# A recommendation tower in slabs: the second slab's ids load ahead of the weights, and the first two tiles' gather indices load together

### Which function is being tuned?

```python
e = jnp.stack([tbl_0[ids[:, 0]], ..., tbl_25[ids[:, 25]]], axis=1)
combined = jnp.concatenate([dense_features[:, None, :], e], axis=1)
interactions = jnp.einsum('bfd,bgd->bfg', combined, combined)
iu, ju = jnp.triu_indices(27, k=1)
z = jnp.concatenate([dense_features, interactions[:, iu, ju]], axis=1)
h = jnp.concatenate([z, dense_features], axis=1)
h = jnp.maximum(h @ W_top1 + b_top1, 0.0)     # 607 x 512
h = jnp.maximum(h @ W_top2 + b_top2, 0.0)     # 512 x 256
y = h @ W_top3                                # 256 x 1
```

### What was edited?

The first index load brings both tiles of the first slab instead of one, and the load of all the others stands behind the nine tables. The second slab's one-hot ids are loaded before the dense layers' weights instead of after them. In the first slab, ScalarE converts the second slab's ids after the first slab's lookups: the first part before it empties the first tile's products, the other two after. The later slabs keep their order.

```diff
-            sp.dma_start(idx[:, 0, :], ids[0:TILE, :]).then_inc(idx_loaded, 16)
+            sp.dma_start(idx[:, 0:SLAB_TILES, :], ids[0:SLAB, :].rearrange("(n p) f -> p n f", p=TILE)).then_inc(idx_loaded, 16)
             load_hot_ids(FIRST, 0)
             load_table(sp, 0)
             load_hot_ids(FIRST, 1)
             load_table(sp, 2)
             load_hot_ids(FIRST, 2)
-            sp.dma_start(idx[:, 1:, :], ids[TILE:, :].rearrange("(n p) f -> p n f", p=TILE)).then_inc(later_idx_loaded, 16)
             load_table(sp, 4)
             load_dense(FIRST)
             load_table(sp, 6)
             load_table(sp, 8)
+            sp.dma_start(idx[:, SLAB_TILES:, :], ids[SLAB:, :].rearrange("(n p) f -> p n f", p=TILE)).then_inc(later_idx_loaded, 16)
+            for part in range(len(ID_PARTS)):
+                load_hot_ids(later(FIRST, 1), part)
             sp.dma_start(w1p.rearrange("p (c n) -> p c n", c=PAIR_CHUNKS),
...
             sp.dma_start(columns[:, :], unit_columns).then_inc(columns_loaded, 16)
-            for part in range(len(ID_PARTS)):
-                load_hot_ids(later(FIRST, 1), part)
             for n in range(SLABS):
...
                 if tile == 0:
                     pool.wait_ge(idx_loaded, 16)
-                elif tile == 1:
+                elif tile == SLAB_TILES:
                     pool.wait_ge(later_idx_loaded, 16)
...
-                        if not is_last(slab):
+                        if not (is_first(slab) or is_last(slab)):
                             for part, when in enumerate((1, 3, 4)):
                                 if t == when:
                                     make_hot_rows(later(slab, 1), part)
+                if is_first(slab):
+                    make_hot_rows(later(slab, 1), 0)
                 mlp_of_previous(0)
...
                 gram_evacuate(slab, 0)
                 if is_first(slab):
+                    for part in range(1, len(ID_PARTS)):
+                        make_hot_rows(later(slab, 1), part)
                     act.wait_ge(w1p_loaded, 16)
```

### Where does the old version spend its time?

The page is one execution under the profiler, slowest core; times in us unless marked ns, Lnnn a source line. Parts: engine busy times, 40 slices in busy tenths (PEclk is TensorE's granted clock), DMA queues, the critical chain, the costliest instruction groups (busy, mean ns, idle before and its releaser), DMA issues.

```text
span 390.3 us, 8841 instructions
## 1 busy us (share of the span) xinstructions
PE 357.8 (92%) x3125; PEld 350.8 (90%) x3125; DVE 193.2 (50%) x518; ACT 162.5 (42%) x300; POOL 273.6 (70%) x279
## 2 busy tenths in 40 slices
PE   0665979999999989999999999999999999999987
PEld 0564979999999989999999989999999989999986
DVE  0497634775257541774257541774257541762113
ACT  2454474245523634355423634355423634235412
POOL 4777777777777777777777777777777777777000
PEclk9989798999999999999999999999999999999999
DMA  7999231642253423532253323532252123524030
GB/s 191 252 262 272 63 109 43 149 99 75 67 134 88 97 64 83 139 94 54 67 125 98 96 66 85 137 90 58 67 126 83 47 67 86 126 53 86 8 72 3
DMA packets 46283, 38.85 MB, mean 100 GB/s; under 512 B 32766, under 2 KB 39158, under 8 KB 46266
## 3 DMA queue, kind: packets, MB, share of 16 engines
q1 hardware_dynamic: 35418, 18.45, 19.4%
q0 software_dynamic: 8704, 17.84, 18.2%
q10 hardware_dynamic: 2144, 2.34, 2.3%
HBM read 33.06 MB, written 5.55 MB: 99 GB/s over the span
## 4 chain that ended last, share of the span: by engine, by line
POOL 52%; issue 17%; PE 17%; SPq 6%; DMA 6%; ACT 1%; DVE 0%; ACTq 0%; POOLq 0%
POOL rows L408 52%; PE lookup L696 6%; SPq L291 5%; PE gram L731 5%; DMA hot_ids<-ids 3%; PE lookup L712 2%; DMA pair_products<-stage 1%; DMA inter<-pair_products 1%; PE mlp L755 1%; PE mlp L756 1%; PE mlp L757 1%; DMA rows<-tbl,idx 1%; PE mlp L826 0%; SPq L335 0%; PE lookup L833 0%
## 5 line engine op out<-in xcount | busy, mean ns | idle before, releaser
L408 POOL DMA_INDIRECT rows<-tbl,idx x272 | 272.8, 1003 | 85.9 <-issue 82.3
L696 PE MATMUL lookup<-hot,table_high 125*128 125x256 f32 x576 | 148.0, 296 | 16.7 <-DVE table_low L575 13.1
L570 DVE TENSOR_SCALAR hot<-hot_rows 128x512 fp32r<-128x512 f16 (+1 forms) x320 | 109.5, 409 | 106.8 <-PE lookup L696 97.5
L696 PE MATMUL lookup<-hot,table_low 125*128 125x256 f32 x576 | 144.6, 289 | 0.0
L696 PEld LDWEIGHTS lookup<-hot,table_high 125*128 125x128 f32 x576 | 114.3, 198 | 18.5 <-issue 13.0
L696 PEld LDWEIGHTS lookup<-hot,table_low 125*128 125x128 f32 x576 | 114.3, 198 | 0.0
L731 PE MATMUL gram<-emb 128*104 128x104 f32 x1024 | 98.1, 257 | 1.1 <-ACT emb L279 0.6
L731 PEld LDWEIGHTS gram<-emb 128*104 128x104 f32 x1024 | 96.9, 174 | 1.6 <-issue 1.6
L472 ACT COPY stage<-gram 104x416 f32<-104x416 f32 x128 | 64.8, 506 | 33.4 <-PE gram L731 33.0
L279 ACT COPY emb<-lookup 128x512 f32<-128x512 f32 (+1 forms) x40 | 21.8, 544 | 104.1 <-PE lookup L696 97.0
L712 PE MATMUL lookup<-ident,rows 128*128 128x128 f32 x272 | 39.6, 277 | 10.8 <-ACT emb L282 9.0
(11 more groups left out here) (77 smaller groups left out, 277.6 us busy)
## 6 DMA issues: line engine op xcount, KB each, us to landing
pair_products<-stage SPq DMA_DIRECT2D x28, 169.0 KB
rows<-tbl,idx POOLq DMA_INDIRECT x272, 2.6
raw<-tbl SPq DMA_DIRECT2D x5, 448.0 KB
hot_ids<-ids SPq DMA_DIRECT2D x8, 256.0 KB
inter<-pair_products SPq DMA_DIRECT2D x16, 117.0 KB
raw<-tbl ACTq DMA_DIRECT2D x4, 448.0 KB
hot_ids<-ids SPq DMA_DIRECT2D x8, 192.0 KB, 3.3
hot_ids<-ids SPq DMA_DIRECT2D x8, 128.0 KB, 3.4
```

The source lines that it names most:

```text
L408: nc.gpsimd.indirect_dma_start(rows[h][:, n * EMBED:(n + 1) * EMBED], None, tables[f], bass.IndirectOffsetOnAxis(idx[:, tile, f:f + 1], ax ...
L570: nc.vector.tensor_scalar(hot[:, k, 0:n, :], hot_rows[:, first:first + n, :], float(k), None, ALU.is_equal).then_inc(hot_made, 1)
L696: last = nc.tensor.matmul(lookup[fill % LOOKUP_BANKS][:, n * SLAB:(n + 1) * SLAB], part[t][:, k * EMBED:(k + 1) * EMBED], hot[0:ROW_PARTS, ...
```

### How long did it take before?

| | |
|---|---|
| median of 3 runs | 392.0 us (391.42 to 393.82) |
| profiled execution | 392.11 us |
| its span | 390.3 us |
| TensorE matmuls busy | 357.8 us (92%) |
| VectorE busy | 193.2 us (50%) |
| ScalarE busy | 162.5 us (42%) |
| GpSimd (POOL) busy | 273.6 us (70%) |
| mean granted TensorE clock | 0.981 |

### What was expected?

The prediction took POOL's indirect gathers to bound the kernel: 392.0 - 0 (earlier ids) + 0.3 (later first index load), rounded to 392.2 us, between 390.2 and 393.8 us 8 times in 10.

### What happened to the run time?

The edit hardly moved the run time (+0.34%).

The changed kernel takes 393.93 us in the median of 20 runs (392.34 to 395.62), the kernel before 392.45 us beside it (390.84 to 395.68). The ratio is 1.0034, with a 95% interval of 1.0017 to 1.0050: about 1.3 us slower. The profiled execution took 394.21 us, with a span of 392.4 us.

What follows compares the result with a forecast made beforehand.

Steps and rivals of the forecast that it cites:

- POOL's gathers set the pace; the span is start, gathers and tail.: Middle of the kernel: 272 gathers on POOL set the pace; span 390.3 us is 4.9 start, 354.5 gathers, 31 tail.
- The earlier ids give TensorE some 5 us that come to nothing.: First slab: with ids ahead of weights TensorE is some 5 us earlier, but next gathers start no earlier; gain 0.
- The lead is spent one slab or two later.: After the first slab: TensorE spends its some 5 us lead waiting for gathered rows, one slab or two later.
- The index load lands 0.3 us later, a tenth of its wait.: Start of POOL's path: first index load, twice the bytes, lands 0.3 us later, a tenth of its 3.3 us.
- The sum, 392.0 + 0.3: Whole kernel: 392.0 - 0 + 0.3, rounded in the prediction to 392.2 us.
- the stated range: Whole kernel's time: between 390.2 and 393.8 us, 8 times in 10.
- The other loads' new order shifts the early gathers by up to a microsecond.: Slow early gathers: the other loads' new order shifts them by up to a microsecond either way.
- The strongest way to the other side: First slab holds one gather released by a TensorE transpose; 5.74 us come off, about 386.3 us; over 1% faster: chance 0.13.

Runs made afterwards that it cites:

- the six variants: Follow-up kernels: ids early alone, two tiles' indices alone, changed packed, four tiles alone, changed with two loads, before with index load issued later; 1.0004 to 1.0229 of before.

### Why was the prediction right in its path and short in one term?

The main cause of the measured 1.3 us: the first index load of the changed kernel brings two tiles' indices in 256 pieces (runs of consecutive bytes) instead of 128 and lands 4.6 us after its issue instead of 3.2 us. All 272 gathers run in one unbroken row on POOL behind it, and their start, 6.3 us instead of 4.9 us, is carried to the end. With only the index loads changed and the ids left late, the kernel was as slow (1.0038 of before, 1.0013 to 1.0064). With the whole change but the same 26 KB laid out in 128 pieces, the first gather started at 4.5 us and the time was that of before (1.0004, 0.9979 to 1.0030). Each of the two intervals is wide; the 24 runs of variants with early ids and an early first gather average 391.87 us, the 24 runs with only the index loads changed 393.09 us, 1.2 us apart (0.6 to 1.8).

Point by point:

- *POOL's gathers set the pace; the span is start, gathers and tail.* Right. In the changed kernel the gathers run from 6.3 to 361.6 us, with no wait but for the first indices, and the tail is 30.8 us, before 30.9 us. But the margin is thin, and TensorE's small wait for rows (1.7 us in all) doesn't show by itself that POOL holds it: the chain of waits leaves the gathers at 314.3 us (before) and 316.6 us (changed; in the six variants anywhere from 272.8 to 353.3 us), and in the two kernels from there TensorE's work and the last slab's transfers set the end, 76.0 and 75.8 us later. So a faster POOL alone would soon meet TensorE; no run here has one. When the unchanged first load was issued behind a table, the first gather started 7.6 us later and the kernel took 400.96 us, 8.8 us more: a delay at the head of this path was paid in full.
- *The earlier ids give TensorE some 5 us that come to nothing.* Right in size and in outcome. The first tile's pairwise products started at 42.95 us instead of 48.24 us. Waits on ScalarE's copies fell from 9.0 to 2.7 us and waits on gathered rows rose from 1.7 to 9.6 us. With the ids early and the index loads as before, the products started 6.0 us earlier and the time stood at 1.0008 of before (0.9979 to 1.0037).
- *The lead is spent one slab or two later.* In the changed kernel most of it went sooner, still in the first slab: a wait of 3.89 us for the second tile's rows, behind which its products started only 1.75 us earlier. There the rows themselves came later. With the ids early and the index loads as before, the lead was 6.0 and 3.3 us at the two tiles of the first slab, 2.4 us at the next tile, and gone at the one after it, one slab later as forecast.
- *The index load lands 0.3 us later, a tenth of its wait.* This is the term that was mis-sized: it measured 1.4 us (the wait rose from 3.3 to 4.7 us). The forecast scaled the wait by the doubled bytes as if nearly all of it were fixed. The bytes turned out to cost nothing that can be seen, as the load of the same 26 KB in 128 pieces landed after 2.9 us, and the step came with the additional pieces. The sum, 392.0 + 0.3, is 392.3 us (it was written as 392.2 us); with 1.4 us it is 393.4 us. Measured were 393.93 us, 0.13 us above the upper end of the stated range, beside 392.45 us for the kernel before: from that start the sum with 1.4 us gives 393.85 us.
- *The other loads' new order shifts the early gathers by up to a microsecond.* Seen early, and not at the end. With the ids and loads moved, the 18th gather started 23.8 to 25.2 us after the first (four profiles), without the move 23.0 to 23.7 us (three), some 1.0 us apart in the mean. From the first gather to the last the two groups overlap (353.5 to 355.8 us and 353.4 to 354.5 us), and the times show no cost of it: 391.87 us in the mean with the early ids and an early first gather, 391.86 us for the kernel before in the same series.
- *The strongest way to the other side, that one gather really waits for a TensorE transpose, and that ScalarE's wait of 5.74 us for ids then comes off the whole.* It didn't happen. The gather that the trace of the kernel before marks as released by a transpose, at 45.94 us, is the 14th of the second tile, and the program has a wait only ahead of a tile's first. The transpose had ended just then. Idle time of 0.3 us beside 270 issue gaps of the same 0.3 us is no wait.

What stays open is why 256 pieces land later. It isn't the bytes (26 KB in 128 pieces: 2.9 us), not a price for each piece (512 pieces: 4.7 us), and not the form of the one load: two loads of one tile each had landed by 5.38 us, the one load by 5.36 us, and of the two only the second was late (4.2 us after its issue, the first 3.3 us). The records of single pieces point to ScalarE's first table, which loads at the same time: from 2.75 to 3.75 us it takes 94% of the DMA engines' time in the changed kernel, and 102 index pieces pass beside 83 of its pieces of 4 KB. In the kernel before, 109 of the 128 pieces were through by 2.75 us. In the changed kernel 73 of 256 were, and of the load of 512 some 240 passed in the 0.5 us after 3.75 us, so both ended at nearly the same time (4.5 and 4.4 us), shortly after the burst. This fits the step between 128 and 256 pieces and its absence up to 512, but no run took the table's load away, so it is argued and not shown.

The Trainium skill, "DMA: Bandwidth & Descriptors", section "Anatomy of one DMA — SWDGE (gpsimd) path", gives about 2.0 us fixed and then bytes at 436 GB/s, by which 13 KB more would be 0.03 us, an estimate from that page, whose fit is for loads issued by GpSimd. For loads issued by SyncE the runs agree on the bytes, with 2.9 us for 26 KB in 128 pieces against 3.2 us for 13 KB, but the 1.4 us between 128 and 256 pieces are no term of that fit. The section "Bandwidth" of the same page of the Trainium skill, also measured on loads issued by GpSimd, says of transfers under 64 KB that they are "descriptor-dominated". The runs agree in part: the same 26 KB took 2.9 us in 128 pieces and 4.6 us in 256, but 512 pieces took 4.7 us.

### What carries over to other kernels?

Find the engine whose instructions run in one row from its first wait to the end, and look at the load it waits for first: what was added to that load's landing was paid in full here, while a lead given to an engine that waits for that row's results was handed back. Put only what the first step needs into the first load, or lay it out so that the number of pieces doesn't grow; both were no slower here than the kernel before. And where the length of that row varies by over 2 us from one profile to the next, read the start of the row in the profile and the effect in the times of many runs.

### What did the runs show of the hardware that was not expected?

The landing time of a small load at the start followed neither its bytes nor a price for each piece: 128 pieces of 104 B took 3.2 us, 128 of 208 B 2.9 us, 256 of 104 B 4.6 us (4.5 us in a second kernel with that load), 512 of 104 B 4.7 us.

While another queue's table, in pieces of 4 KB, took 94% of the DMA engines' time for 1 us, the pieces of 104 B passed about one for one with it (102 beside 83). Behind that burst, in 0.5 us, 272 small pieces passed in the kernel that loads four tiles' indices first.

The load's place in the order counted for far more, in the one profile that shows it. Issued at 2.14 us, behind the first ids (128 KB) and a table (500 KB), instead of at 0.74 us, the same 13 KB took 9.5 us to land instead of 3.2 us, as the DMA view of that kernel's first 16 us shows:

```profile
idx<-ids SPq DMA_DIRECT2D x1, 13.0 KB, 9.5
```
